# Two expert-routing passes, their choice and ranking done by groups of tiles in place of tile by tile

**Profile.** One profiled execution on the slowest core, in us unless ns is written; L12 is line 12 of the kernel. 1 busy time (PEld: TensorE's weight loads), 2 busy tenths in 40 slices (PEclk: granted clock), 3 DMA queues, 4 the chain that ended last, 5 costly groups with the idle time before them and its releaser, 6 DMA issues. The chain is left out here.

```text
span 1729.0 us, 64632 instructions
## 1 busy us (share of the span) xinstructions
PE 1434.9 (83%) x20936; PEld 1205.3 (70%) x20937; DVE 1185.4 (69%) x4329; ACT 714.7 (41%) x1998; POOL 939.9 (54%) x1898
## 2 busy tenths in 40 slices
PE   3777878887739995999999999999968887739991
PEld 2555768876539993777777777777757775529991
DVE  4555258866756663888888888888869997753334
ACT  1445257652214442444444444444435552215550
POOL 1445027775846663556556556556535555855661
PEclk9888889985569996999999999999989996559996
DMA  5888552111122212112111111101000000112224
GB/s 171 237 235 230 155 158 85 56 49 41 49 59 70 64 56 66 62 58 80 33 31 40 36 31 40 36 31 43 15 2 2 0 0 28 49 53 73 70 64 156
DMA packets 105410, 121.57 MB, mean 70 GB/s; under 512 B 13729, under 2 KB 84770, under 8 KB 105314
## 3 DMA queue, kind: packets, MB, share of 16 engines
q1 hardware_dynamic: 88802, 83.43, 16.3%
q0 software_dynamic: 12288, 34.82, 6.6%
q10 hardware_dynamic: 4224, 2.10, 0.4%
HBM read 89.74 MB, written 30.56 MB: 70 GB/s over the span
## 5 line engine op out<-in xcount | busy, mean ns | idle before, releaser
L1270 POOL TENSOR_TENSOR p_pS<-p_pT 128x512 f32<-128x512 f32 x128 | 162.5, 1270 | 120.2 <-ACT p_pT L1148 120.2
L1198 DVE TENSOR_REDUCE p_nm<-six 128x2 f32<-128x514 f32 x256 | 176.4, 689 | 9.1 <-PE six L1081 3.4
L1649 PE MATMUL bank<-sb_w,m_experts_aT 128*128 x1152 | 155.1, 278 | 2.6 <-ACT m_experts_aT L1678 2.2
L1628 POOL DMA_INDIRECT expert_outputs<-m_experts_y,m_experts_dest x144 | 142.2, 987 | 26.1 <-POOL m_experts_tiny L1627 15.3
L1665 PE MATMUL six<-m_experts_xT,m_experts_w 128*128 128x128 f32 x1152 | 155.7, 279 | 0.0
L905 POOL TENSOR_TENSOR p_score<-p_score,p_mx 128x512 f32<-128x512 f32 x64 | 67.0, 1048 | 146.4 <-DVE p_mx L852 146.4
L1649 PEld LDWEIGHTS bank<-sb_w,m_experts_aT 128*128 128x128 f32 x1152 | 140.9, 193 | 5.7 <-issue 5.6
L1566 POOL DMA_INDIRECT expert_inputs<-m_route_x,m_route_slot x128 | 127.4, 995 | 30.5 <-issue 21.5
L1665 PEld LDWEIGHTS six<-m_experts_xT,m_experts_w 128*128 128x128 f32 x1152 | 143.1, 195 | 1.0 <-issue 0.8
L1162 ACT ACTIVATE p_kv<-bank 128x512 f32<-128x512 f32 x128 | 76.5, 598 | 151.2 <-PE bank L1091 151.2
L1023 PE MATMUL six<-p_q_all,p_kv 32*128 32x128 f32 x2048 | 117.1, 295 | 5.3 <-issue 5.3
(11 more groups left out here) (265 smaller groups left out, 4063.4 us busy)
## 6 DMA issues: line engine op xcount, KB each, us to landing
p_ctxT<-ctxT SPq DMA_DIRECT2D x64, 514.0 KB, 3.8
p_ctxN<-ctxN POOLq DMA_DIRECT2D x32, 516.0 KB, 6.5
m_experts_x<-expert_inputs SPq DMA_DIRECT2D x144, 64.5 KB
bd_scores<-p_rows SPq DMA_DIRECT2D x32, 256.0 KB, 2.6
p_bd<-bd_scores SPq DMA_DIRECT2D x32, 256.0 KB, 2.7
sb_w<-w SPq DMA_DIRECT2D x32, 256.0 KB, 2.9
p_y<-expert_outputs SPq DMA_DIRECT2D x32, 128.0 KB, 2.0
m_combine_y<-expert_outputs SPq DMA_DIRECT2D x8, 512.0 KB, 7.3
```

Source lines behind the costliest of these rows:

```text
L1198: nc.vector.tensor_reduce(top, bank[:, :, 0:CTX], AX.X, ALU.max, negate=True).then_inc(s[most], 1)
L1270: nc.gpsimd.tensor_tensor(pS[:, b % 2], pT[:, b % 2, :, 0:P], pT[:, b % 2, :, P:2 * P], ALU.add).then_inc(s["added_up"], 1)
L1628: nc.gpsimd.indirect_dma_start(m.ys_dram[:, :], bass.IndirectOffsetOnAxis(ap=dest[:, t.par:t.par + 1], axis=0), y[:, t.par, :], None).then ...
L1649: last = nc.tensor.matmul(ps[6 + t.two][:, 0:D], aT[:, t.two, f * P:(f + 1) * P], m.w2[:, DS(held[p] + f * D, D)], start=(f == 0), stop=(f ...
```

**Old kernel.**

- median of 3 runs: 1731.64 us
- profiled execution, its own time: 1730.69 us
- span in its profile: 1729.0 us
- mean granted TensorE clock: 0.886
- granted clock in the first routing pass, 400 to 490 us: 0.50
- POOL, DVE busy, 410 to 430 us: 16.38 us, 16.49 us of 20
- POOL, DVE busy, 450 to 470 us: 16.33 us, 15.58 us of 20
- DMA share, 450 to 470 us: 0.15
- indirect scatters (two passes, 128): min, median, max: 954, 983, 1527 ns
- scatter, issue to landing, median: 2.3 us
- first routing pass: first instruction, end of last scatter, end of last DVE step: 397.84, 493.74, 495.73 us

**Task.**

```python
logits = xf @ Wg                                   # 4096 x 8 (layer 1: router_w)
top_vals, top_idx = jax.lax.top_k(logits, TOP_K)   # TOP_K = 2
gate_score = jax.nn.softmax(top_vals, axis=-1)
one_hot = jax.nn.one_hot(top_idx, Wg.shape[1], dtype=xf.dtype)
comb = jnp.einsum('tke,tk->te', one_hot, gate_score) * alpha   # alpha in layer 0 only
for e in range(Wg.shape[1]):
    ...
    out = out + y * comb[:, e:e + 1]
```

**Change tried.** The 32 tiles are taken in five groups of 4, 8, 8, 8 and 4 tiles, in straight-line code without a loop. Four transposes go to one bank and are copied out in one ScalarE instruction of 128x512; the logits of a group lie side by side in one bank and are copied once. The choice is made for a whole group by twelve dependent DVE instructions of 128x64 (128x32 in the groups of four): maximum, equality, position, one-hot, twice, and their sum. Ranks of a group come from one product with the triangle, one product with ones for each further tile of the group, and one with the carry of the groups before. `x` and `slot` have a place for each tile, so no scatter has to be waited for before a buffer is used again, and the destination column of all of `x` is written by two instructions at the start. The small POOL instruction on `tiny` ahead of each pair of scatters is gone. DVE takes the norms of group g after it has placed the rows of group g-1.

```diff
-        "loaded", "z", "zT_ps", "zT", "logit_ps", "logits", "best", "which", "whichf", "hot", "both", "gap", "cum", "rank_ps",
-        "ranked", "prod", "slotf", "slot", "dest", "pad", "x", "go", "count_ps", "step", "exp", "mapped", "gaps")}
-    SETS = 4
-    scattered = [m.sem(name + f"_scattered{n}") for n in range(SETS)]
+        "loaded", "z", "zT_ps", "zT", "logit_ps", "logits", "rev", "top", "carry", "rank_ps", "ranked", "prod", "slotf",
+        "slot", "dest", "pad", "x", "count_ps", "step", "exp", "mapped", "gaps")}
+    scattered = m.sem(name + "_scattered")
     ident = c[:, C_ID:C_ID + P]
     tri, ones = c[:, C_TRI:C_TRI + P], c[:, C_ONES:C_ONES + P]
     iota, base = c[:, C_IOTA:C_IOTA + E], c[:, C_BASE:C_BASE + E]
-    STAGES = 6
     scaled = layer == 0
     LOADS = 2 if scaled else 1
+    QUAD, RING, TOP = 4, 8, 12
+    GROUPS = [(0, 4), (4, 12), (12, 20), (20, 28), (28, 32)]
...
-        z, zT, x = sb("z", [P, 2, P]), sb("zT", [P, 2, P]), sb("x", [P, SETS, TOPK, WIDTH])
-        wg = sb("wg", [P, E])
-        logits, best, which = sb("logits", [P, 2, E]), sb("best", [P, 2, E]), sb("which", [P, 2, E], U32)
-        whichf = sb("whichf", [P, 2, TOPK])
+        z, zT, x = sb("z", [P, RING, P]), sb("zT", [P, 2, QUAD * P]), sb("x", [P, TILES, TOPK, WIDTH])
+        wg, rev = sb("wg", [P, E]), sb("rev", [P, E])
+        logits, rest, same = (sb(n, [P, RING, E]) for n in ("logits", "rest", "same"))
+        most, place = sb("most", [P, RING, TOPK]), sb("place", [P, RING])
         hot = sb("hot", [P, TILES * TOPK * E])
-        cum, both = sb("cum", [P, 2, E]), sb("both", [P, 2, E])
-        rank, prod = sb("rank", [P, 2, E]), sb("prod", [P, 2, TOPK, E])
-        slotf, slot = sb("slotf", [P, 2, TOPK]), sb("slot", [P, SETS, TOPK], I32)
+        both, rank, prod = sb("both", [P, 2, RING * E]), sb("rank", [P, RING, E]), sb("prod", [P, RING, TOPK, E])
+        carry, total = sb("carry", [P, len(GROUPS) + 1, E]), sb("total", [P, E])
+        slotf, slot = sb("slotf", [P, 2, RING * TOPK]), sb("slot", [P, TILES * TOPK], I32)
         gap, ex, den = sb("gap", [P, TILES]), sb("ex", [P, TILES]), sb("den", [P, TILES])
         pad = sb("pad", [P, PADS, WIDTH])
-        tiny = sb("tiny", [P, 1])
...
         @block.tensor
         def _(pe):
             pe.wait_ge(s["loaded"], 16 * LOADS)
-
-            def work(at):
-                t = at(1)
-                if t.live:
-                    pe.wait_ge(s["z"], t.nth())
-                    if t.past(2):
-                        pe.wait_ge(s["zT"], t.before(2))
-                    nc.tensor.transpose(ps[t.two][:, 0:P], z[:, t.two, :], ident).then_inc(s["zT_ps"], 1)
-                t = at(4)
-                if t.live:
-                    pe.wait_ge(s["both"], t.nth())
-                    pe.wait_ge(s["cum"], t.nth())
-                    if t.past(2):
-                        pe.wait_ge(s["ranked"], t.before(2))
-                    out = ps[6 + t.two][:, 0:E]
-                    nc.tensor.matmul(out, tri, both[:, t.two, :], start=True, stop=False)
-                    last = nc.tensor.matmul(out, ones, cum[:, t.two, :], start=False, stop=True)
-                    last.then_inc(s["rank_ps"], 1)
-                t = at(2)
-                if t.live:
-                    pe.wait_ge(s["zT"], t.nth())
-                    if t.past(2):
-                        pe.wait_ge(s["logits"], t.before(2))
-                    nc.tensor.matmul(ps[4 + t.two][:, 0:E], zT[:, t.two, :], wg[:, :],
-                                     start=True, stop=True).then_inc(s["logit_ps"], 1)
-            over_tiles(pe, STAGES, work, unroll=SETS)
-            pe.wait_ge(s["cum"], TILES + 1)
-            pe.wait_ge(s["logits"], TILES)
-            last = nc.tensor.matmul(ps[4][:, 0:E], ones, cum[:, TILES % 2, :], start=True, stop=True)
-            last.then_inc(s["count_ps"], 1)
+            for g, (t0, t1) in enumerate(GROUPS):
+                logit_ps, rank_ps = ps[4 + g % 2], ps[6 + g % 2]
+                for quad in range(t0 // QUAD, t1 // QUAD):
+                    tiles = range(quad * QUAD, (quad + 1) * QUAD)
+                    for t in tiles:
+                        pe.wait_ge(s["z"], t + 1)
+                        if t == tiles[0] and quad >= 4:
+                            pe.wait_ge(s["zT"], quad - 3)
+                        nc.tensor.transpose(ps[quad % 4][:, t % QUAD * P:(t % QUAD + 1) * P], z[:, t % RING, :],
+                                            ident).then_inc(s["zT_ps"], 1)
+                    pe.wait_ge(s["zT"], quad + 1)
+                    if g >= 2:
+                        pe.wait_ge(s["logits"], g - 1)
+                    for t in tiles:
+                        last = nc.tensor.matmul(logit_ps[:, (t - t0) * E:(t - t0 + 1) * E],
+                                                zT[:, quad % 2, t % QUAD * P:(t % QUAD + 1) * P], wg[:, :],
+                                                start=True, stop=True)
+                    last.then_inc(s["logit_ps"], 1)
+                n, chosen = t1 - t0, both[:, g % 2, :]
+                pe.wait_ge(s["top"], TOP * (g + 1))
+                pe.wait_ge(s["carry"], 1 + 2 * g)
+                if g >= 2:
+                    pe.wait_ge(s["ranked"], g - 1)
+                nc.tensor.matmul(rank_ps[:, 0:n * E], tri, chosen[:, 0:n * E], start=True, stop=False)
+                for later in range(1, n):
+                    nc.tensor.matmul(rank_ps[:, later * E:n * E], ones, chosen[:, 0:(n - later) * E], start=False, stop=False)
+                nc.tensor.matmul(rank_ps[:, 0:n * E], ones, carry[:, g, :].unsqueeze(1).broadcast_to([P, n, E]),
+                                 start=False, stop=True).then_inc(s["rank_ps"], 1)
+            pe.wait_ge(s["carry"], 1 + 2 * len(GROUPS))
+            pe.wait_ge(s["logits"], LAST_GROUP + 1)
+            nc.tensor.matmul(ps[4][:, 0:E], ones, carry[:, len(GROUPS), :], start=True, stop=True).then_inc(s["count_ps"], 1)
 
         @block.scalar
         def _(act):
-            def work(at):
-                t = at(2)
-                if t.live:
-                    act.wait_ge(s["logit_ps"], t.nth())
-                    if t.past(2):
-                        act.wait_ge(s["which"], t.before(2))
-                    nc.scalar.activation(logits[:, t.two, :], ps[4 + t.two][:, 0:E], ACT.Copy).then_inc(s["logits"], 1)
-                t = at(1)
-                if t.live:
-                    act.wait_ge(s["zT_ps"], t.nth())
-                    if t.past(2):
-                        act.wait_ge(s["logit_ps"], t.before(2))
-                    nc.scalar.activation(zT[:, t.two, :], ps[t.two][:, 0:P], ACT.Copy).then_inc(s["zT"], 1)
-                t = at(5)
-                if t.live:
-                    act.wait_ge(s["slotf"], t.nth())
-                    if t.past(SETS):
-                        act.wait_ge(scattered[t.par], t.half * 16 * TOPK)
-                    nc.scalar.activation(slot[:, t.par, :], slotf[:, t.two, :], ACT.Copy).then_inc(s["slot"], 1)
-                    where = c[:, C_DEST:C_DEST + TOPK * TILES][:, t.cols(TOPK)]
-                    nc.scalar.activation(x[:, t.par, :, D], where, ACT.Copy).then_inc(s["dest"], 1)
-            over_tiles(act, STAGES, work, unroll=SETS)
-            act.wait_ge(s["gap"], TILES)
+            for k in range(TOPK):
+                where = c[:, C_DEST:C_DEST + TOPK * TILES].rearrange("p (t k) -> p t k", k=TOPK)[:, :, k]
+                nc.scalar.activation(x[:, :, k, D], where, ACT.Copy).then_inc(s["dest"], 1)
+            for g, (t0, t1) in enumerate(GROUPS):
+                n = t1 - t0
+                for quad in range(t0 // QUAD, t1 // QUAD):
+                    act.wait_ge(s["zT_ps"], (quad + 1) * QUAD)
+                    if quad >= 2:
+                        act.wait_ge(s["logit_ps"], quad - 1)
+                    nc.scalar.activation(zT[:, quad % 2, :], ps[quad % 4][:, :], ACT.Copy).then_inc(s["zT"], 1)
+                act.wait_ge(s["logit_ps"], t1 // QUAD)
+                if g >= 1:
+                    act.wait_ge(s["top"], TOP * g)
+                nc.scalar.activation(logits[:, 0:n, :], ps[4 + g % 2][:, 0:n * E].rearrange("p (t e) -> p t e", e=E),
+                                     ACT.Copy).then_inc(s["logits"], 1)
+                act.wait_ge(s["slotf"], g + 1)
+                nc.scalar.activation(slot[:, TOPK * t0:TOPK * t1], slotf[:, g % 2, 0:TOPK * n], ACT.Copy).then_inc(s["slot"], 1)
+            act.wait_ge(s["top"], TOP * len(GROUPS))
             nc.scalar.activation(ex[:, :], gap[:, :], ACT.Exp).then_inc(s["exp"], 1)
...
         @block.vector
         def _(dve):
+            tt, ts, red = nc.vector.tensor_tensor, nc.vector.tensor_scalar, nc.vector.tensor_reduce
+
+            def norm(t):
+                if t >= RING:
+                    dve.wait_ge(s["zT_ps"], t - RING + 1)
+                ts(z[:, t % RING, :], m.X[:, t * D:(t + 1) * D], m.MEAN[:, t:t + 1], m.RZ[:, t:t + 1],
```

(205 more changed lines are left out.)

**After the run.** The kernel now needs 0.53% more time.

The changed kernel takes 1739.17 us (median of 19 runs, 1733.92 to 1746.47) against 1729.83 us before in the same comparisons (19 runs, 1725.19 to 1740.16). The ratio is 1.0053, with a 95% interval from 1.0038 to 1.0067: slower by 9 us, within 6.6 and 11.6 us.

A forecast was written before the change was run, and what follows sets the result against it. GpSimd's scatters were taken to pace each routing pass: 3 us later start plus 6 us dry less 3 us closer spacing, 6 us more per pass, 12 us in two, 1743 us, taken as 1742 us, range 1731 to 1750 us.

The forecast's parts named there:

- GpSimd sets the pace and the DVE work is hidden: Routing pass: 64 scatters 1.34 us apart on average set the pace; the DVE work and waits removed hide behind them.
- the first scatter comes 3 us later: Start of the pass: first slots wait for a group of four; first scatter at 410.5 us, 3 us later.
- GpSimd then runs dry once, for 6 us: After the first eight scatters, until 421 us: the second group is ready at 427 us, so GpSimd idles 6 us.
- The full groups behind it stayed ahead: Later groups: a full group takes about 18 us against 20.6 us of scatters, so GpSimd stays fed.
- the two costs are added: Per pass: 3 us for the later start and 6 us for running dry both count in full in the sum.
- removing the small instruction brings 3 us a pass: Scatter spacing without `tiny`: 1.29 us throughout, 64 scatters in 83 us in place of 86, 3 us less per pass.
- the earlier job table and padding stores are worth nothing: End of the pass: both go early under the scatters, worth nothing as long as GpSimd ends last.
- The forecast of 6 us a pass: Net cost per routing pass: 3 + 6 - 3 = 6 us more, 12 us in two passes.
- the 1 to 2 us taken off for overlap counted twice: Whole-kernel sum: 1743 us from the terms, taken as 1742 us for some overlap counted twice.

**Why the prediction was right.**

The forecast was 1742 us in a range of 1731 to 1750 us, slower; the kernel took 1739.17 us, slower by 0.53%. The main cause: GpSimd, which issues 64 scatters in each routing pass one behind the other, is the pace of the pass. The groups make it start 3.2 us later and leave it without slots for 5.65 us after its first eight scatters, where the regular gap is 0.30 us; the removal of a small instruction gives back less than that. With the dry stretch cut to 0.88 us by putting the next group's transposes ahead of the ranks, at the same work, each pass took 5.1 us less, and the kernel 1722.5 us in place of 1739.2 us; 10.2 of those 16.7 us are found in the passes, and the rest is unexplained.

The sum of the first pass, as measured between the two traces: later first scatter +3.24 us (12.96 less 9.72), dry stretch +5.35 us (5.65 less the regular 0.30), closer spacing -4.02 us (87.50 less 5.35 is 82.15, before 86.17), shorter way from the last scatter to the experts -0.67 us: +3.90 us, from 105.19 to 109.09 us. The second pass grew by 4.28 us.

- That GpSimd sets the pace and the DVE work is hidden: right. DVE ran 51 us less in the whole kernel (1185.4 to 1134.5 us) and executed 714 instructions fewer, and the time rose. Before, DVE was busy 16.5 of 20 us in the pass and GpSimd 16.4, so the busy shares don't tell the two apart. The waits do: behind its first scatter GpSimd never waited longer than the regular 0.31 us, while DVE had to wait for scatters to land before it could write the next row of `x` (six times from 410 to 490 us, 5.3 us in all), as here (timeline, kernel before):

```profile
477.91 0.41 DVE L1463 TENSOR_SCALAR m_route_x<-sb_X,sb_MEAN,sb_RN 128x256 f32<-128x256 f32 x1 [0.84 <-DMA expert_inputs<-m_route_x,m_route_slot]
```

- That the first scatter comes 3 us later, since four tiles have to be through all stages in place of one: right, 3.2 us. With a first group of eight it came another 5.9 us later.
- That GpSimd then runs dry once, for 6 us: right in place and nearly in size. The second group's chain took 16.5 us from the slots of the first, and four tiles give GpSimd 10 us of work. The full groups behind it stayed ahead, as forecast: their slots came 17.8 us apart (18 forecast), and a group of eight gives 20.2 us of scatters.
- That the two costs are added: right. With four groups of eight the dry stretch was gone and the start 5.86 us later, and a pass took 109.7 and 109.0 us, as with 4, 8, 8, 8, 4.
- That removing the small instruction brings 3 us a pass: the mechanism right, the size short. The scatters follow each other every 1.26 to 1.27 us, not every 1.29 us, and the stretch of scatters without the dry part became 4.0 us shorter. With the instruction put back a pair took 2.63 us in place of 2.53 us, and a pass 3.4 us more. No run separates the other 0.6 us of the 4.0; the rows fit the end of the pass, where three GpSimd instructions beside DVE's work on the table of jobs took 1.4 us longer than usual before the change, and two took 0.7 us longer after it.
- That the earlier job table and padding stores are worth nothing: nearly. The way from the end of the last scatter to the first load of the experts went from 9.30 to 8.63 us in the first pass and from 8.85 to 8.68 us in the second, where DVE and the stores had ended level with GpSimd before.

The forecast of 6 us a pass was therefore 2 us too high, 1 us of it in the spacing and the rest in the dry stretch and the end of the pass. The terms add up to 12 us for the two passes, against 8.2 us in the traces. That the forecast rise of 10.4 us (1731.64 to 1742 us) came within about 1 us of the 9.3 us between the medians is in part luck: the 1 to 2 us taken off for overlap counted twice name no term, and 1 us of the measured rise lies outside the passes.

The duration of 0.96 us that the profile shows for a scatter is not that of its data: the kernel before had a median of 2.3 us from issue to landing, at a DMA share of 0.15 in the middle of the pass. The Trainium skill, Perfetto Trace Analysis, section "DMA Instruction — SWDGE (GPSIMD)" (a DMA whose descriptors GpSimd makes in software), says that the profiled end of such an instruction is the end of the making of its descriptors, not of the transfer; by that reading, the trace agrees.

**What to carry to other kernels.**

Where one engine issues a fixed series of transfers and is without slack, grouping the work of the engines that feed it saves nothing by itself and can cost twice: the first group's whole latency ahead of the first transfer, and a dry stretch wherever a group's latency is longer than the transfers of the group before it (16.5 against 10 us here). Compare just these two numbers for each pair of neighbouring groups before choosing sizes. The dry stretch nearly goes (5.65 to 0.88 us) when the front of the next group is issued ahead of the last steps of the present one, at no extra work. An instruction removed from the pacing engine is worth what it adds to the spacing, not its own duration: the small one ran for 0.20 us and added 0.10 us to each pair, since half of it fell into the gap between two scatters.

**What was not expected of the hardware.**

In each pass two scatters of the changed kernel took 1.28 to 1.36 us in place of 0.96 us. They lie beside DVE's instructions of 128x576 with two inputs from SBUF (timeline of the first pass, both engines):

```profile
475.11 0.96 POOL L1580 DMA_INDIRECT expert_inputs<-m_route_x,m_route_slot  x1 [0.31 <-issue]
475.34 0.76 DVE L1544 TENSOR_TENSOR m_route_owner<-sb_const,m_route_first 128x576 f32<-128x576 f32 x1
476.13 0.76 DVE L1545 TENSOR_TENSOR m_route_upper<-sb_const,m_route_end 128x576 f32<-128x576 f32 x1
...
476.37 1.35 POOL L1580 DMA_INDIRECT expert_inputs<-m_route_x,m_route_slot  x1 [0.30 <-issue]
476.92 0.76 DVE L1546 TENSOR_TENSOR m_route_owner<-m_route_owner,m_route_upper 128x576 f32<-128x576 f32 x1
477.71 0.76 DVE L1547 TENSOR_TENSOR m_route_upper<-m_route_owner,sb_const 128x576 f32<-128x576 f32 x1
478.03 1.28 POOL L1580 DMA_INDIRECT expert_inputs<-m_route_x,m_route_slot  x1 [0.30 <-issue]
```

What counts in the rows is the start. A scatter that starts while such an instruction runs takes longer by nearly the rest of it: 0.39 us with 0.52 us left, 0.32 us with 0.44 us left. The last scatter of the first pass before the change does the same, 0.57 us longer with 0.70 us left:

```profile
492.15 0.76 DVE L1532 TENSOR_TENSOR m_route_value<-m_route_owner,m_route_q 128x576 f32<-128x576 f32 x1
492.21 1.53 POOL L1566 DMA_INDIRECT expert_inputs<-m_route_x,m_route_slot  x1 [0.30 <-DMA expert_inputs<-m_route_x,m_route_slot]
```

A scatter that is already under way when such an instruction starts keeps its 0.96 us, as the one at 475.11 us does, and holds up nobody: the DVE instruction beside it takes its usual 0.76 us.

The other way round, one norm of 128x128, 0.34 us in the median, took 1.85 us in the changed kernel. It starts at 395.42 us, while GpSimd clears `pad` from 395.36 to 397.18 us, and ends just behind that. This cost nothing, since TensorE waited until 397.42 us for a load. The Trainium skill, SBUF — State Buffer, section "SBUF: two separate sides", describes an exclusive lock on a pair of ports that VectorE and GpSimd share, for which the one that starts second waits in full, and names DVE instructions with two SBUF inputs among those that take it, but only against a GpSimd instruction that reads SBUF. The rows agree with it in that a later starter waits for about the rest of the other. They don't agree where a scatter starts first, for then DVE isn't held up. No row tells what a scatter reads from SBUF, and no run here takes the neighbours away, so this cause is argued and not shown.
